# A decoder layer on one core: the context added by the output product, four context buffers, and feed-forward weights rounded at the attention's start

## The chip, the cores and the metric

The kernel runs on one core of a Trainium2 chip. The metric is the device time of one execution in microseconds; the figure is the median of 3 runs. The engines named below are TensorE (PE, its weight loads PEld), VectorE (DVE), ScalarE (ACT), GpSimd (POOL) and SyncE (SP, which only issues transfers here). TensorE's clock has two levels, 1.2 and 2.4 GHz; the profile gives the granted clock of a stretch as a share of the higher one.

## The reference, cut to what matters

The layer takes x of 16 tiles of 128 rows by 256 features and a context of the same shape, and adds three sublayers to x, each on a layer-normalised copy:

```
x = x + moe(layernorm(x))              # 8 experts, top 2, plus a shared expert
x = x + xattn(layernorm(x), ctx)       # below
x = x + ffn(layernorm(x))              # ternary weights, 8-bit rows

def xattn(input1, input2, ...):        # input2 is the context
    theta = theta_w @ input2 + theta_b
    phi   = phi_w @ input1 + phi_b
    p     = softmax(theta.T @ phi)
    g     = g_w @ input1 + g_b
    t     = p @ g
    h     = relu((t - mean(t)) * rsqrt(var(t) + eps) * gamma + beta)
    return out_w @ h + out_b + input2

def weight_quant(w):
    scale = 1.0 / clip(mean(abs(w)), 1e-5)
    return clip(round(w * scale), -1, 1) / scale
```

So the context is added to the attention's result, and each of the three feed-forward weights (256 by 1024 values each) needs the mean of its magnitudes before it can be rounded to -1, 0 or 1.

## The kernel before

The work is in three stages. The mixture of experts runs over 7 groups of 4 tiles (`groups`, `NGR` = 7; index `n` runs to 8, since a group is worked on in four consecutive steps: `ahead`, `here`, `back`, `last`). The attention runs over 8 pairs of tiles (`NP` = 8; step `p` runs from -1 to 9). In step `p` pair `p+1` is `ahead` (expert rows added, normalised), pair `p` is `here` (theta, phi, g, scores, softmax numerator), pair `p-1` is `back` (softmax division, transposes, the product with g), and pair `p-2` is `last` (layer norm, relu, output product, sum). The feed-forward stage is again a pipeline over the 8 pairs, and its first steps stand inside the attention's steps 6, 7 and 8 (`ffn_behind`).

Each engine has its own program, written out by hand in this order; an engine executes its instructions strictly in the order of the program, and semaphores tie the engines together. No scheduler moves anything. The names that the prediction's steps touch, with their lines:

- On DVE the expert rows of the pair ahead are added to x by L959 (four instructions a step, in two halves), the statistics of the pair ahead are L1070 to L1076, the row maxima of the scores are L1083 (two instructions), the scale for the normalisation is L1102, and the last pair's sum is L1113. The softmax's reciprocal is L1025.
- On ACT the normalised rows of the pair ahead are written by L1347. The time from one L1347 to the next is called a step's length below: step 3 is the time from the L1347 in step 2's program to the one in step 3's. The softmax exponentials are L1339, the division is L1304, and bias copies are L1310 and L1312.
- On PE theta is L1542, phi L1548, g L1557, the transposes of the softmax L1569, the scores L1580, the product with g L1590, the output product L1598, and the mixing of the statistics L1607.
- On POOL the context is added to x by L604 (one instruction a pair, semaphore `a_res`); L598 and L608 are small powers, and L521 issues the gathers of expert rows.
- On SP `load_ctx` (L444) loads the context of a pair into one of two halves of `ctx_sb`; pairs 2 to 7 wait for `a_theta` and `a_res` of the pair before.

The feed-forward weights lie in `digit_region` long before the attention. Their handling is spread over the attention: the magnitudes are summed on ACT (L1329) in steps 0, 1 and 2, one weight a step (`FFN_ABS_AT`); in step 3 TensorE adds the sums over the partitions (L1535) and DVE makes the scales (L743, L744, L1030); in steps 4, 5 and 6 one weight a step is scaled and rounded by DVE (`round_weights`, L749), brought to bf16 by ACT (`less_magic`, L1174), and clipped by DVE one step later (`clip_weights`, L755).

Of the kernel before, what the change touches and what calls it, by code (L numbers as in the profile page):

```python
# [24 lines left out]
P = 128  # L25
# [10 lines left out]
def decoder_layer(  # L36
# [33 lines left out]
    with ExitStack() as stack:  # L70
# [161 lines left out]
        ctx_sb = work_region.take([P, 2, 2, H])  # L232
# [30 lines left out]
        ffn_abs = fh[:, 0, :].bitcast(BF16)  # L263

        def as_half(ap):
# [35 lines left out]
        ctx_here = [sem("ctx_even"), sem("ctx_odd")]  # L301
# [4 lines left out]
         a_res, a_xout) = (  # L306
# [3 lines left out]
                "wo", "res", "xout"))  # L310
# [73 lines left out]
        FFN_ABS_AT = {0: 0, 1: 1, 2: 2}  # L384
        FFN_JOB_AT = {4: MOE_JOBS, 5: MOE_JOBS + 1, 6: MOE_JOBS + 2}
# [9 lines left out]
        def _(sp):  # L395
# [54 lines left out]
            load_ctx(0, 0)  # L450
            load_ctx(1, 1)
# [4 lines left out]
            with sp.Fori(1, NP // 2) as i:  # L456
                for q in range(2):
                    load_ctx(2 * i + q, q)
# [10 lines left out]
        def _(pool):  # L469
# [123 lines left out]
            for p in range(-1, NP + 2):  # L593
# [27 lines left out]
        def _(dve):  # L621
# [399 lines left out]
            for p in range(-1, NP + 2):  # L1021
# [31 lines left out]
                if p in FFN_JOB_AT:  # L1053
                    round_weights(FFN_JOB_AT[p])
# [67 lines left out]
        def _(act):  # L1122
# [73 lines left out]
            for n in range(NGR + 2):  # L1196
# [40 lines left out]
                for m in begun:  # L1237
                    less_magic(m)

# [57 lines left out]
            for p in range(-1, NP + 2):  # L1297
# [26 lines left out]
                if p in FFN_ABS_AT:  # L1324

                    i = FFN_ABS_AT[p]
# [332 lines left out]
```

## Time and profile before

| | |
|---|---|
| median of 3 runs | 332.67 us (332.55 to 332.74) |
| the profiled execution's own time | 332.65 us |
| its span, first to last instruction | 330.4 us |
| PE, DVE, ACT, POOL busy | 195.6, 222.8, 229.4, 144.2 us |
| mean granted TensorE clock | 0.739 |

The 2.25 us between the span and the profiled time lie around the program and are taken as fixed. No engine is busy for more than 69% of the span; the stages take turns at being limited by different engines, so the shares say little by themselves and the timeline of a stage has to be read. The attention's steps lie between about 127 and 228 us, the end of the mixture of experts before, and the feed-forward stage behind.

### The profile page before, as it was taken

To read this page: it belongs to the slowest core of one execution; us is meant where nothing else is said; L and a number is where in the kernel's file an instruction comes from. 1 tells how busy PE (TensorE), PEld (TensorE's weight loads), DVE (VectorE), ACT (ScalarE), POOL (GpSimd) and SP (SyncE) were. 2 spreads that over 40 slices of the span, in tenths; PEclk is the share of its full clock that TensorE was granted. 3 is DMA by queue.
4 is the path that set the end of the run, shared out by engine and by line. 5 is a ranking of instruction groups with operands and counts; after the bars stand their busy time and mean duration, and the time that the engine had idled before them with its cause. 6 is when DMAs were issued, how large, how long until landed. Compare 5 with 4: busy or idle time off the path is not lost. (4 is left out here: it accounts for less than half of the span.)

```text
span 330.4 us, 4210 instructions
## 1 busy us (share of the span) xinstructions
PE 195.6 (59%) x1099; PEld 116.8 (35%) x1106; DVE 222.8 (67%) x627; ACT 229.4 (69%) x499; POOL 144.2 (44%) x263
## 2 busy tenths in 40 slices
PE   0950540564564622698866973926456787777764
PEld 0220430343343411466543642513113444444443
DVE  4569627938889647547879898442748768787621
ACT  1578898698888823677967787433618879798971
POOL 5640276011001283866664523263073776767330
PEclk9995555556777855656998597657758989789957
DMA  6999684900051131335433500000000000000010
GB/s 190 348 346 313 171 226 117 380 5 0 6 168 64 64 95 34 105 86 96 64 73 69 83 2 1 0 1 0 2 0 0 33 18 32 33 19 32 16 49 32
DMA packets 24775, 27.87 MB, mean 84 GB/s; under 512 B 3888, under 2 KB 21808, under 8 KB 24752
## 3 DMA queue, kind: packets, MB, share of 16 engines
q1 hardware_dynamic: 22640, 21.81, 21.3%
q0 software_dynamic: 2112, 5.79, 9.1%
q8 instruction: 9, 0.15, 0.2%
q14 instruction: 14, 0.11, 0.1%
HBM read 21.79 MB, written 5.80 MB: 84 GB/s over the span
## 5 line engine op out<-in xcount | busy, mean ns | idle before, releaser
L1479 PE MATMUL bank<-row_region,work_region 128*128 128x512 bf16 x121 | 34.8, 434 | 6.6 <-DVE work_region L980 4.2
L1389 PE MATMUL bank<-ident,work_region 128*128 128x128 f32 x56 | 15.2, 447 | 38.1 <-ACT work_region L1135 38.1
L521 POOL DMA_INDIRECT raw_region<-expert_rows,tok_slot x32 | 31.2, 975 | 14.3 <-issue 8.1
L1251 ACT ACTIVATE work_region<-bank,work_region 128x512 f32<-128x512 f32 x32 | 21.9, 687 | 16.8 <-PE bank L1479 9.1
L980 DVE TENSOR_TENSOR work_region<-bank,work_region 128x512 f32<-128x512 f32 x32 | 22.0, 690 | 15.7 <-ACT work_region L1251 15.0
L515 POOL TENSOR_TENSOR m<-m,minus_half 128x4 f32<-128x4 f32 x7 | 8.0, 1149 | 49.0 <-DVE m L918 49.0
L1510 PE MATMUL bank<-row_region,work_region 128*128 128x256 bf16 x128 | 21.6, 325 | 8.4 <-DVE work_region L991 6.0
L1389 PEld LDWEIGHTS bank<-ident,work_region 128*128 128x128 f32 x56 | 8.0, 202 | 43.9 <-ACT work_region L1135 43.9
L1479 PEld LDWEIGHTS bank<-row_region,work_region 128*128 128x128 bf16 x128 | 13.1, 111 | 25.4 <-issue 14.5
L509 POOL DMA_INDIRECT work_region<-centred_rows,slot_tok x12 | 11.8, 980 | 21.6 <-DVE slot_tok L836 18.2
L1339 ACT ACTIVATE work_region<-bank,work_region 128x256 f32<-128x256 f32 x32 | 14.7, 472 | 8.8 <-DVE work_region L1083 8.8
L1257 ACT ACTIVATE work_region<-work_region,magic 128x1024 f32<-128x1024 f32 x16 | 19.6, 1230 | 1.2 <-POOL work_region L580 1.2
L985 DVE TENSOR_REDUCE work_region<-work_region 128x1 f32<-128x1024 f32 x16 | 19.5, 1216 | 0.3
L544 POOL TENSOR_TENSOR work_region<-x_sb,work_region 128x512 f32<-128x512 f32 x8 | 8.3, 1040 | 24.6 <-issue 19.8
L1510 PEld LDWEIGHTS bank<-row_region,work_region 128*128 128x128 bf16 x128 | 13.6, 112 | 14.4 <-DVE work_region L991 7.3
L998 DVE SCALAR_TENSOR_TENSOR work_region<-bank,work_region,x_sb 128x256 f32<-128x256 f32 x16 | 7.7, 481 | 14.6 <-PE bank L1510 14.6
L1304 ACT ACTIVATE work_region<-work_region 128x256 f32<-128x256 f32 x32 | 13.6, 500 | 5.0 <-DVE work_region L1025 5.0
L1135 ACT ACTIVATE work_region<-work_region,magic,m 128x256 f32<-128x256 f32 x28 | 14.6, 593 | 3.2 <-DVE m L724 3.2
L1262 ACT ACTIVATE work_region<-work_region 128x1024 bf16<-128x1024 f32 x16 | 16.7, 1046 | 0.0
L959 DVE SCALAR_TENSOR_TENSOR x_sb<-raw_region,tok_w,x_sb 128x256 f32<-128x256 f32 x32 | 16.4, 558 | 0.0
L1491 PE MATMUL bank<-ident_half,work_region 128*128 128x128 f16 x128 | 11.2, 237 | 8.7 <-ACT work_region L1257 8.7
L1212 ACT ACTIVATE work_region<-work_region,magic,m 128x128 f32<-128x128 f32 x28 | 11.5, 490 | 6.8 <-DVE m L886 6.8
(255 smaller groups left out, 611.6 us busy)
## 6 DMA issues: line engine op xcount, KB each, us to landing
digit_region<-in_L_ffn_w_dram SPq DMA_DIRECT2D x3, 1024.0 KB, 7.1
centred_rows<-row_region SPq DMA_DIRECT2D x1, 2080.0 KB, 15.6
x_sb<-in_x_dram SPq DMA_DIRECT2D x4, 512.0 KB, 7.6
digit_region<-in_x_by_feature_dram SPq DMA_DIRECT2D x4, 512.0 KB, 8.4
raw_region<-in_L_attn_Wg_dram SPq DMA_DIRECT2D x1, 2048.0 KB, 13.7
work_region<-in_ctx_dram SPq DMA_DIRECT2D x8, 256.0 KB, 2.7
out_dram<-work_region SPq DMA_DIRECT2D x16, 128.0 KB, 1.7
expert_rows<-raw_region SPq DMA_DIRECT2D x3, 512.0 KB, 3.2
```

What stands on the lines that cost most here:

```text
L521: nc.gpsimd.indirect_dma_start(yg[:, k, j, :], None, y_dram, bass.IndirectOffsetOnAxis(ap=tok_slot[:, k, j:j + 1], axis=0)).then_inc(yg_in ...
L959: nc.vector.scalar_tensor_tensor(out=x_sb[:, j, :], in0=yg[:, k, j, :], scalar=tok_w[:, k, j:j + 1], in1=x_sb[:, j, :], op0=ALU.mult, op1= ...
L980: nc.vector.tensor_tensor(fh[:, j % 4, i * HALF:(i + 1) * HALF], bank[2 * i + 1][:, :], fsg[:, i, :], ALU.mult).then_inc(f_h, 1)
L985: nc.vector.tensor_reduce(fu[:, j // 2 % 2, 1, j % 2:j % 2 + 1], fh[:, j % 4, :], AX.X, ALU.max, apply_absolute_value=True).then_inc(f_ama ...
L1135: nc.scalar.activation(qm[:, n % 2, t, :], xn[:, n % 2, t, :], ACT.Identity, bias=magic[:, 0:1], scale=m1[:, n % 2, 4, t:t + 1]).then_inc( ...
L1251: nc.scalar.activation(fsg[:, i, :], bank[2 * i][:, :], ACT.Silu, scale=fx[:, n % 2, 7, q:q + 1]).then_inc(f_sg, 1)
L1257: nc.scalar.activation(fh[:, j % 4, :], fh[:, j % 4, :], ACT.Identity, bias=magic[:, 2:3], scale=fu[:, j // 2 % 2, 8, j % 2:j % 2 + 1]).th ...
L1262: nc.scalar.activation(fsq[:, j % 2, :], fh[:, j % 4, :], ACT.Square, accum_out=fu[:, j // 2 % 2, 0, j % 2:j % 2 + 1]).then_inc(f_sq, 1)
L1339: nc.scalar.activation(p_sb[:, here % 2, b, c, :], bank[2 + b][:, c * H:(c + 1) * H], ACT.Exp, bias=nmax[:, b, c:c + 1], accum_out=rsum[:, ...
L1389: ins = nc.tensor.transpose(bank[4 + t // 2][:, c:c + P], qm[:, n % 2, t, k * P:(k + 1) * P], ident[:, :])
L1479: ins = nc.tensor.matmul(bank[2 * i + u][:, :], fqT[:, n % 2, q, k, :], up_q[u][:, k, i * HALF:(i + 1) * HALF], start=(k == 0), stop=(k == ...
L1510: ins = nc.tensor.matmul(bank[7][:, j % 2 * H:(j % 2 + 1) * H], fhT[:, j % 2, k * P:(k + 1) * P], down_q[:, k, :], start=(k == 0), stop=(k ...
```

## The change

The context is no longer added on POOL. TensorE adds it: the output product of a pair is preceded by a product of the identity with the context, in fp32, into the same bank, and the output product then accumulates on it. The two context buffers become four (two in `work_region`, two in `row_region`), and a load waits for the output product of the pair four before. The third part moves the feed-forward weights: the magnitudes are summed on ACT behind the last two steps of the mixture of experts (two weights at `n` = 7, one at `n` = 8), the total and the scales are made in step -1, two weights are rounded in step -1 and one in step 0, and the clips stand in steps 0 and 1. The output of the magnitudes' pass, which nobody reads, goes to `raw_region`.

```diff
-        ctx_sb = work_region.take([P, 2, 2, H])
+        ctx_pairs = work_region.take([P, 2, 2, H])
+        more_ctx_pairs = row_region.take([P, 2, 2, H])
+        ctx_of = [ctx_pairs[:, 0], ctx_pairs[:, 1], more_ctx_pairs[:, 0], more_ctx_pairs[:, 1]]
...
-        FFN_ABS_AT = {0: 0, 1: 1, 2: 2}
-        FFN_JOB_AT = {4: MOE_JOBS, 5: MOE_JOBS + 1, 6: MOE_JOBS + 2}
+        FFN_JOBS = range(MOE_JOBS, MOE_JOBS + 3)
+        FFN_JOBS_AT = {-1: FFN_JOBS[:2], 0: FFN_JOBS[2:]}
... (SP)
-            def load_ctx(p, q):
-                free(sp, a_theta, p - 1)
-                free(sp, a_res, p - 1)
-                sp.dma_start(ctx_sb[:, q, :, :], ctx_in[bass.ds(p * 2, 2)].rearrange("b p h -> p b h"))\
-                    .then_inc(ctx_here[q], 16)
+            def load_ctx(p):
+                free(sp, a_wo, p - 3)
+                sp.dma_start(ctx_of[p % 4], ctx_in[2 * p:2 * p + 2].rearrange("b p h -> p b h"))\
+                    .then_inc(ctx_here[p % 4], 16)
...
+            sp.wait_ge(e_f1, 2 * NGR)
+            for p in range(2, NP):
+                load_ctx(p)
... (POOL, step p)
-                if here is not None:
-
-                    pool.wait_ge(ctx_here[here % 2], 16 * (here // 2 + 1))
-                    pool.wait_ge(a_xln, here + 1)
-                    xp = x_sb[:, 2 * here:2 * here + 2, :]
-                    nc.gpsimd.tensor_tensor(xp, xp, ctx_sb[:, here % 2], ALU.add).then_inc(a_res, 1)
... (DVE, step p)
-                if p == max(FFN_ABS_AT) + 1:
+                if p == -1:
                     dve.wait_ge(fwtot_ps, 1)
                     weight_scales(bank[1][:, H + 4:H + 7], C_W, NCOL)
                     dve.wait_ge(wmean_done, 3)
                     link(nc.vector.reciprocal(winv[:, C_W:NCOL], wmean[:, C_W:NCOL]))
+                    for m in FFN_JOBS_AT[p]:
+                        round_weights(m)
...
-                if p in FFN_JOB_AT:
-                    round_weights(FFN_JOB_AT[p])
+                if p == 0:
+                    for m in FFN_JOBS_AT[p]:
+                        round_weights(m)
...
-                if p - 1 in FFN_JOB_AT:
-                    clip_weights(FFN_JOB_AT[p - 1])
+                for m in FFN_JOBS_AT.get(p - 1, ()):
+                    clip_weights(m)
...
-                    dve.wait_ge(a_res, last + 1)
... (ACT, end of step n of the mixture of experts)
+                for i in {NGR: (0, 1), NGR + 1: (2,)}.get(n, ()):
+                    act.wait_ge(fw_in, 48)
+                    act.wait_ge(wsum_done, C_W + i)
+                    nc.scalar.activation(ffn_abs[:, :], w_f[:, i, :], ACT.Abs,
+                                         accum_out=wsum[:, C_W + i:C_W + i + 1]).then_inc(wsum_done, 1)
... (PE, step p)
+                    free(pe, a_xout, 2 * last)
+                    if last == NP - 1:
+                        pe.wait_ge(a_tvar, NP)
+                    for b in range(2):
+                        nc.tensor.matmul(bank[7 - 2 * b][:, 0:H], ident[:, :], ctx_of[last % 4][:, b, :],
+                                         start=True, stop=False)
                     pe.wait_ge(a_relu, last + 1)
-                    free(pe, a_xout, 2 * last)
                     for b in range(2):
                         half = slice(b * L, b * L + L)
                         ins = nc.tensor.matmul(bank[7 - 2 * b][:, 0:H], out_w[half, :], relu_sb[half, :],
-                                               start=True, stop=True)
+                                               start=False, stop=True)
                     ins.then_inc(a_wo, 1)
```

The order on DVE, from the end of the mixture of experts into the attention's step -1, before:

```order
L946 MEMSET work_region 128x128
L949 MEMSET work_region 64x64 x2
L959 SCALAR_TENSOR_TENSOR x_sb<-raw_region,tok_w,x_sb 128x256 x4
L1070 BN_STATS work_region<-x_sb 128x6 x2
L1074 BN_AGGR work_region<-work_region 128x2 x2
L1076 TENSOR_SCALAR work_region<-work_region 128x2
L1102 SCALAR_TENSOR_TENSOR work_region<-work_region 128x2
```

And on DVE at the same place now (L955 is the L959 of before, `wmean`, `winv` and `digit_region` belong to the feed-forward weights):

```order
L942 MEMSET work_region 128x128
L945 MEMSET work_region 64x64 x2
L739 TENSOR_TENSOR wmean<-bank,inv_count 128x3
L740 TENSOR_SCALAR wmean<-wmean 128x3
L1026 RECIPROCAL winv<-wmean 128x3
L745 TENSOR_SCALAR digit_region<-digit_region,winv 128x2048 x2
L955 SCALAR_TENSOR_TENSOR x_sb<-raw_region,tok_w,x_sb 128x256 x4
L1069 BN_STATS work_region<-x_sb 128x6 x2
L1073 BN_AGGR work_region<-work_region 128x2 x2
L1075 TENSOR_SCALAR work_region<-work_region 128x2
L1101 SCALAR_TENSOR_TENSOR work_region<-work_region 128x2
```

The scales and two roundings now stand ahead of the first pair's expert rows and its statistics; the third rounding stands between the two halves of the expert rows of pair 1.

The order on PE in one of the full steps (here 7, where the last pair is 5) and the step behind it, before:

```order
L1580 MATMUL bank<-work_region 128x256 x4
L1590 MATMUL bank<-work_region 64x256 x4
L1598 MATMUL bank<-work_region,out_w 128x256 x2
L1607 MATMUL bank<-work_region 128x2
L1569 MATMUL bank<-ident,work_region 128x128 x8
L1590 MATMUL bank<-work_region 64x256 x4
```

And on PE at the same place now:

```order
L1576 MATMUL bank<-work_region 128x256 x4
L1586 MATMUL bank<-work_region 64x256 x4
L1594 MATMUL bank<-work_region,ident 128x256 x2
L1599 MATMUL bank<-work_region,out_w 128x256 x2
L1608 MATMUL bank<-work_region 128x2
L1565 MATMUL bank<-ident,work_region 128x128 x8
L1586 MATMUL bank<-work_region 64x256 x4
```

Two products (L1594) are new in each of the steps 2 to 9, between the product with g and the output product. They read the context and the identity, and so need nothing that the step computes.

## Rows read from the trace of the kernel before

**Rows 1.** The page: granted TensorE clock in tenths, 40 slices of the span.

```profile
PEclk9995555556777855656998597657758989789957
```

**Rows 2.** Windows, steps 1 and 3 to 7 of the attention.

```profile
core 0: us, PE busy (x) PEld busy (x) DVE busy (x) ACT busy (x) POOL busy (x), PEclk, DMA share, GB/s
139.50:149.87 10.37, 8.07 (x38) 5.63 (x38) 5.62 (x19) 8.45 (x23) 7.18 (x8) 0.67 0.41 87
160.21:169.64 9.43, 6.53 (x50) 4.17 (x49) 8.96 (x29) 6.60 (x19) 4.75 (x7) 1.00 0.42 67
169.64:180.59 10.95, 7.85 (x48) 5.29 (x47) 9.12 (x27) 8.71 (x22) 6.38 (x8) 0.84 0.47 74
180.59:191.54 10.95, 9.43 (x48) 6.13 (x47) 9.12 (x27) 8.61 (x23) 5.22 (x6) 0.69 0.46 72
191.54:201.89 10.35, 6.36 (x48) 3.99 (x47) 9.99 (x28) 8.60 (x23) 2.54 (x3) 1.00 0.01 2
201.89:217.15 15.26, 10.27 (x48) 6.34 (x47) 9.87 (x28) 6.94 (x21) 4.33 (x8) 0.63 0.00 1
```

**Rows 3.** Timeline: start us, duration, engine, line; last MoE group, attention's start.

```profile
123.28 0.69 ACT L1235 ACTIVATE work_region<-bank,magic 128x512 bf16<-128x512 f32 x1 [0.56 <-PE bank L1464]
...
126.86 1.67 DVE L959 SCALAR_TENSOR_TENSOR x_sb<-raw_region,tok_w,x_sb 128x256 f32<-128x256 f32 x4
...
130.78 1.09 ACT L1347 ACTIVATE work_region<-x_sb,work_region 128x256 f32<-128x256 f32 x2 [5.31 <-DVE work_region L1102]
```

**Rows 4.** Timeline: one pass that sums a weight's magnitudes; its total taken.

```profile
133.88 1.91 ACT L1329 ACTIVATE work_region<-digit_region 128x2048 bf16<-128x2048 f32 x1
...
135.69 0.20 ACT L1329 ACTIVATION_READ_ACCUMULATOR work_region<-digit_region 128x1 f32 x1
...
160.19 0.30 PEld L1535 LDWEIGHTS bank<-wsum,ones 128*128 128x128 f32 x2
...
161.57 0.18 DVE L1030 RECIPROCAL winv<-wmean 128x3 f32<-128x3 f32 x1
```

**Rows 5.** Timeline: rounding a weight on DVE (steps 4, 6), its second half on ACT.

```profile
173.99 1.89 DVE L749 TENSOR_SCALAR digit_region<-digit_region,winv 128x2048 f32<-128x2048 f32 x1
...
175.91 2.00 ACT L1174 ACTIVATE row_region<-digit_region,magic 128x2048 bf16<-128x2048 f32 x1 [0.33 <-DVE digit_region L749]
...
195.90 1.27 DVE L749 TENSOR_SCALAR digit_region<-digit_region,winv 128x2048 f32<-128x2048 f32 x1
```

**Rows 6.** Timeline of step 3: DVE and POOL.

```profile
162.64 1.89 DVE L959 SCALAR_TENSOR_TENSOR x_sb<-raw_region,tok_w,x_sb 128x256 f32<-128x256 f32 x2
...
162.97 1.28 POOL L604 TENSOR_TENSOR x_sb<-x_sb,work_region 128x512 f32<-128x512 f32 x1
...
167.11 1.29 DVE L1083 TENSOR_REDUCE work_region<-bank 128x2 f32<-128x512 f32 x2
...
169.52 0.88 DVE L1113 SCALAR_TENSOR_TENSOR x_sb<-bank,abias,x_sb 128x256 f32<-128x256 f32 x2
```

**Rows 7.** Timeline: DVE waits for the scores in step 1; TensorE's scores in step 5.

```profile
147.04 1.29 DVE L1083 TENSOR_REDUCE work_region<-bank 128x2 f32<-128x512 f32 x2 [2.14 <-PE bank L1580]
...
186.10 2.08 PE L1580 MATMUL bank<-work_region 64*128 64x256 f32 x8
```

**Rows 8.** Timeline: product nearest in shape to the new one, at both clocks.

```profile
126.88 1.12 PE L1542 MATMUL bank<-work_region,theta_w 128*64 128x256 f32 x4 [1.83 <-DVE work_region L949]
...
180.64 0.65 PE L1542 MATMUL bank<-work_region,theta_w 128*64 128x256 f32 x4
```

**Rows 9.** Groups by line: clips of the rounded weights on DVE; total us, mean ns.

```profile
L755 DVE TENSOR_SCALAR row_region<-row_region 128x2048 bf16<-128x2048 bf16 x3 | 2.1, 688 | 0.1
```

**Rows 10.** Timeline: scores in steps 3 and 7; output product in step 8.

```profile
164.37 1.14 PE L1580 MATMUL bank<-work_region 64*128 64x256 f32 x8
...
209.20 2.08 PE L1580 MATMUL bank<-work_region 64*128 64x256 f32 x8
...
224.97 1.23 PE L1598 MATMUL bank<-work_region,out_w 64*128 64x256 f32 x4
```

More of the change, by code:

```diff
@@ L262, in decoder_layer @@
         fo = work_region.take([P, 4, H])
-        ffn_abs = fh[:, 0, :].bitcast(BF16)
+        raw_region.at = 12 * H
+        ffn_abs = raw_region.take([P, KH * F], BF16)
         def as_half(ap):
@@ L300, in decoder_layer @@
         fw_in, fwtot_ps, aw_in = sem("fw_in"), sem("fwtot_ps"), sem("aw_in")
-        ctx_here = [sem("ctx_even"), sem("ctx_odd")]
+        ctx_here = [sem(f"ctx_here{q}") for q in range(4)]
         (a_x, a_mv, a_var, a_rstd, a_nmr, a_xln, a_theta, a_phi, a_thsb, a_phsb, a_g, a_gsb, a_s, a_max, a_exp,
          a_rinv, a_pn, a_pT, a_pTsb, a_tx, a_row, a_st, a_stps, a_tvar, a_trstd, a_h1, a_h2, a_relu, a_wo,
-         a_res, a_xout) = (
+         a_xout) = (
             sem("a_" + n) for n in (
@@ L309, in decoder_layer @@
                 "exp", "rinv", "pn", "pT", "pTsb", "tx", "row", "st", "stps", "tvar", "trstd", "h1", "h2", "relu",
-                "wo", "res", "xout"))
+                "wo", "xout"))
         (f_mean, f_c, f_far, f_f1, f_a, f_qm, f_t1, f_qT, f_up, f_sg, f_h, f_sq, f_amax, f_f2, f_hm, f_t3,
@@ L442, in _ @@
                     sp.dma_start(dst[rows_at, :], src).then_inc(aw_in, 16)
-            def load_ctx(p, q):
-                free(sp, a_theta, p - 1)
-                free(sp, a_res, p - 1)
-                sp.dma_start(ctx_sb[:, q, :, :], ctx_in[bass.ds(p * 2, 2)].rearrange("b p h -> p b h"))\
-                    .then_inc(ctx_here[q], 16)
-            load_ctx(0, 0)
-            load_ctx(1, 1)
+            def load_ctx(p):
+                free(sp, a_wo, p - 3)
+                sp.dma_start(ctx_of[p % 4], ctx_in[2 * p:2 * p + 2].rearrange("b p h -> p b h"))\
+                    .then_inc(ctx_here[p % 4], 16)
+            load_ctx(0)
+            load_ctx(1)
             for g in range(XG):
@@ L455, in _ @@
                              y_st[:, g % 2, :, :]).then_inc(y_out[g], 16)
-            with sp.Fori(1, NP // 2) as i:
-                for q in range(2):
-                    load_ctx(2 * i + q, q)
+            sp.wait_ge(e_f1, 2 * NGR)
+            for p in range(2, NP):
+                load_ctx(p)
             for j in range(NT):
@@ L1323, in _ @@
                     nc.scalar.activation(relu_sb[:, :], h_sb[:, :], ACT.Relu).then_inc(a_relu, 1)
-                if p in FFN_ABS_AT:
-                    i = FFN_ABS_AT[p]
-                    act.wait_ge(fw_in, 48)
-                    act.wait_ge(wsum_done, C_W + i)
-                    nc.scalar.activation(ffn_abs[:, :], w_f[:, i, :], ACT.Abs,
-                                         accum_out=wsum[:, C_W + i:C_W + i + 1]).then_inc(wsum_done, 1)
-                if p in FFN_JOB_AT:
-                    less_magic(FFN_JOB_AT[p])
+                for m in FFN_JOBS_AT.get(p, ()):
+                    less_magic(m)
                 if here is not None:
@@ L1532, in _ @@
                 _ahead, here, back, last = pairs_at(p)
-                if p == max(FFN_ABS_AT) + 1:
+                if p == -1:
                     pe.wait_ge(wsum_done, NCOL)
@@ L1537, in _ @@
                 if here is not None:
-                    pe.wait_ge(ctx_here[here % 2], 16 * (here // 2 + 1))
+                    pe.wait_ge(ctx_here[here % 4], 16 * (here // 4 + 1))
                     free(pe, a_phsb, here)
@@ L1542, in _ @@
                         ins = nc.tensor.matmul(bank[0][b * L:b * L + L, 0:H], theta_w[:, :],
-                                               ctx_sb[:, here % 2, b, :], start=True, stop=True)
+                                               ctx_of[here % 4][:, b, :], start=True, stop=True)
                     ins.then_inc(a_theta, 1)
```

## The prediction, made before the changed kernel ran

> **What bounds the kernel now.** I read the page's line of the granted clock first, then the attention in windows of one step each, then the timeline around three places: the attention's start, a full step, and steps 7 and 8. The page's clock line is to show that TensorE's clock goes up and down between its two levels all through the attention, which is slices 15 to 27 [rows 1]. The windows show what a step costs and with which clock: 10.37 us in step 1 at 0.67, 9.43 in step 3 at 1.00, 10.95 in steps 4 and 5 at 0.84 and 0.69, 10.35 in step 6 at 1.00, and 15.26 in step 7 at 0.63, which is taken to its follower's L1025 since no L1347 ends it [rows 2]. The DVE column next to them says who is the limit. In steps 3 to 6 DVE is busy for 8.96 of 9.43, 9.12 of 10.95 twice and 9.99 of 10.35 us; in step 1 only for 5.62 of 10.37. So from step 3 on DVE nearly fills the step at a high clock, and at the low clock a step lasts over 10 us whatever DVE does: in step 1 it waits 2.14 us for the scores [rows 7].
>
> The attention's start is a serial chain on DVE. ACT ends its last group at 123.97 (123.28 + 0.69), DVE begins with the first pair's expert rows at 126.86, and ACT waits 5.31 us for DVE before its first normalised rows at 130.78 [rows 3]. The chain from L959 to L1347 is thus 3.92 us, and nothing else can start the pipeline.
>
> **The change part by part.**
>
> *The magnitudes.* A pass is 1.91 us and ends with its accumulator read at 135.89, 2.01 us after its start [rows 4]. Three of them from 123.97 end at 130.0. They fill ACT's wait, and cost ACT nothing; the table load that follows ends before DVE is ready. The three passes that leave steps 0 to 2 gave nothing to wait for: in step 1 DVE waits for TensorE [rows 7]. I count 0 there.
>
> *The scales.* From TensorE's weight load at 160.19 to the end of the reciprocal at 161.75 it is 1.56 us [rows 4]. With 0.1 for the signal from ACT, DVE has the scales at 131.7. DVE would have started L959 at 126.86; it is blocked behind this wait, with everything that feeds the pipeline. On PE the same sums hold back pair 0's theta, which nobody needs before phi.
>
> *Two roundings ahead of the first pair.* L749 took 1.27 us in step 6 and 1.89 in step 4 [rows 5]. The longer ones lay beside POOL's addition, which is gone, so I take 1.27: 131.7 + 2.54 = 134.25, against 126.86. The start is 7.4 us late; at 1.89 each it would be 8.6, and if the signals cost nothing 7.3. I take **+7.5**. The POOL gathers of pair 2 stand behind the first pair's power and move with it; the second halves on ACT (2.00 us each [rows 5]) run from 133.0 to about 137, beside DVE's 3.92 us, and end before L1347 at 138.3. The third rounding stands in step 0, where DVE waits for g, and its second half takes the place of a pass of the same length: 0. The clips (0.69 each [rows 9]) fall into waits for the exponentials in step 0, or beside the slow TensorE in step 1: 0, and up to 0.7 if not.
>
> *What leaves DVE in steps 3 to 6.* Step 3 loses the scales (about 0.8 of them on DVE). It also loses POOL's addition of 1.28 us, beside which L959's half took 1.89 us, where both halves together took 1.67 in step -1: 1.0 [rows 3, 6]. 9.43 - 0.8 - 1.0 = 7.6 us is DVE's floor for any of these steps. The Trainium skill, "SBUF — State Buffer", section "Who interferes with whom", says that a DVE instruction with two inputs in SBUF and a GpSimd instruction that reads SBUF exclude each other for a whole instruction; by that rule the 1.0 comes back wherever the two met, and the row of 1.89 agrees. TensorE's busy time in step 3 was 6.53 at the high clock [rows 2], 7.2 with the new products. As three engines would then be near 7.5 and wait for one another, I take 8.3 a step as long as the clock is high. Steps 3 to 6 lasted 9.43 + 10.95 + 10.95 + 10.35 = 41.68 us: 4 x 8.3 = 33.2 gives **-8.5**; at 7.9 it would be -10.1.
>
> *At the low clock.* In step 5 the scores end at 188.18 (186.10 + 2.08 [rows 7]), and from the start of L1083 to the next L1347 it is 2.53 us (167.11 to 169.64 [rows 2, 6]). 190.7 less the step's start at 180.59 is 10.1 us, so a low step gives back only 0.85 of 10.95 and 0.2 of 10.35. The gain hangs on the clock.
>
> *Which clock.* Step 3 had 1.00 with TensorE busy 69% of the step; the clock fell in step 4, behind an idle stretch of TensorE in which DVE was late with L1113 at 169.52 [rows 2, 6]. With steps of 8.3 us and 7.2 busy it is at 87%, with no such stretch. The Trainium skill, "TensorE: Matmul & The Clock Gate", Part 1, says that the clock is throttled by default and that activity releases it; by that rule shorter steps hold it up, and steps 4 to 7 get the high level. The clock dropping in spite of this is a rival below.
>
> *Step 7.* It ran at 0.63; its scores took 2.08 us where step 3's took 1.14 [rows 10]. Three such blocks (g, transposes, scores) stand before its end: 3 x 0.94 = 2.8, and one clip of 0.69 leaves DVE [rows 9], less 0.65 for the new product. I take **-2.7**; only the clip and a little less if the clock is low: -0.4.
>
> *The new products.* Two fp32 products of 256 columns a pair, each in two passes as theta is: 0.65 us at the high clock, 1.12 at the low one [rows 8]. Their weights are 128 wide instead of 64, so up to 1.3. In steps 3 to 7 they stand where TensorE waited for the statistics, or are in the 7.2 above. In step 2 they push theta by 0.1. In step 8 the product with g, the output product of 1.23 us (low clock) and L1113 follow one another on the path [rows 10]: **+1.1**. In step 9 they run while TensorE waits for relu, even with the new wait for `a_tvar`, which comes before it: 0. Nothing else queued behind them there is earlier than relu.
>
> *Four buffers and loads.* A load of the context is waited for by nobody in the trace of before; the pairs come two steps ahead now at least. 0 both ways.
>
> Sum: +7.5 + 0.1 - 8.5 - 2.7 + 1.1 = -2.5. The profiled execution took 332.65 us, span and 2.25 us around it, and stands 0.02 under the median. 332.65 - 2.5 = 330.15, and I say **330.2 us**.
>
> **The rivals.**
>
> *The clock falls as before.* For it: in the attention before the high level never held for more than about two of the page's slices, some 16 us [rows 1], and steps 1 and 2 stay slow. Against it: the density above. Then step 3 gives 1.4, step 4, half low, 1.9 (10.95 less 9.0, between 7.9 and 10.1), step 5 0.85, step 6 0.2, step 7 0.4, together 4.8 against 8.7 of cost: +3.9, 336.5 us. The change is slower from the point where the clock is low in two of the five steps 3 to 7, since each low step takes back about 1.8 us (10.1 - 8.3).
>
> *It falls once.* One step at 10.1 and step 7 half: +1.8 + 1.3 on the forecast: 333.3 us, no change.
>
> *Steps 1 and 2 get the high clock too, and steps run at DVE's floor.* Step 2 would give up to 2, the others 0.4 each: 330.2 - 3 = about 327 us. For it: the clock in step 1 was 0.67, so it was up for a third of it. Against it: nothing in steps 0 and 1 is denser than before.
>
> *The change doesn't do what it says*, so that the weights' work is not on the path at the start: this would need an earlier end of the magnitudes, but ACT has no room before 123.97 in its order. I give it nothing of its own.
>
> **How the numbers follow.** Forecast 50%, clock as before 25%, one fall 15%, the faster one 10%. A difference of 0.2% (0.7 us) is what a measurement here can tell from none. Of the forecast's 50 I count 45 faster, 3 the same and 2 slower, of the one fall's 15 I count 3, 5 and 7, the 25 of the second are slower and the last 10 faster: faster 0.58, same 0.08, slower 0.34. The forecast's own range is 328.5 to 332. The costs' bounds (start 7.3 to 8.6, low-clock steps to all gains) reach 327 to 337; cutting the outer tenth on each side leaves 328.0 to 336.2.
>
> **What would show it.** L1347's first start at 138.3 instead of 130.78 (the start); steps 1 and 2 still near 10.3 us; steps 3 to 6 near 8.3 us with a granted clock of 1.00; L959 at 0.87 a half with no 1.89; no wait of ACT longer than 1 us in those steps; in step 8 the new product at 1.1 us between the product with g and the output product. The prediction is wrong if the clock in steps 4 to 7 is at 0.5 for long, or if the first L1347 starts much before or after 138.3.

## The result, and the profile after

The change makes the kernel slower by a little. The median of 17 runs is 334.25 us (330.25 to 337.36), against 330.12 us (328.87 to 332.74) in 17 runs of the kernel before beside them; the ratio is 1.0079, with an interval of 1.0045 to 1.0113. Ratios here leave out a kernel's runs over 1.5% above its fastest, medians do not, so the two differ where runs spread. The forecast said 330.2 us and faster. The time lies in its range; the sign is wrong.

The profiled execution of the changed kernel was the fastest of its 17 (330.25 us, span 328.4), the one of before near the top of its range (332.65). Held against each other, these two show a gain that the medians don't have. For the accounts below both kernels were therefore profiled once more, as `before_again` and `after_again`; those two executions lie near their own medians (331.41 against 331.73, 333.33 against 333.10). The page of the changed kernel, its first profile:

```profile
PE 198.8 (61%) x1138; PEld 118.2 (36%) x1138; DVE 217.5 (66%) x627; ACT 229.3 (70%) x499; POOL 135.4 (41%) x255
...
PEclk9995555565777855556978989967658897799779
...
POOL raw_region L523 9%; DMA raw_region<-expert_rows,tok_slot 5%; PE bank L1475 4%; DMA x_sb<-in_x_dram 3%; PE bank L1385 3%; ACT work_region L1133 2%; PE bank L1506 2%; ACT work_region L1254 2%; PE bank L1435 2%; ACT work_region L1265 2%; ACT raw_region L1192 2%; DVE work_region L976 2%; DVE work_region L981 1%; DVE m L716 1%; ACT work_region L1210 1%
```

The clock line still goes up and down through the attention, as in [rows 1]. POOL is busy for less (135.4 us, 144.2 before), yet its gathers of expert rows, L523 (L521 before), now head the chain that ended last.

The lines of the changed kernel: L1343 is the L1347 of before, L955 the L959, L745 the L749, L1075 the L1076, L1048 the L1050, L600 and L604 are POOL's small powers L598 and L608, and L1594 is the new product. The windows of the attention's steps 1 to 7 in it, which answer to [rows 2] (columns as there):

```profile
146.41:156.72 10.31, 7.87 (x38) 5.50 (x38) 5.57 (x20) 6.41 (x20) 5.70 (x7) 0.64 0.25 52
156.72:166.48 9.76, 7.38 (x52) 4.68 (x51) 7.08 (x25) 6.63 (x22) 5.77 (x7) 1.00 0.47 71
166.48:177.28 10.80, 10.36 (x52) 6.73 (x51) 7.37 (x26) 6.84 (x22) 5.94 (x7) 0.68 0.53 65
177.28:185.47 8.19, 7.30 (x52) 4.59 (x51) 7.28 (x26) 6.50 (x19) 3.82 (x5) 1.00 0.60 88
185.47:195.43 9.96, 8.93 (x52) 5.91 (x51) 7.26 (x26) 6.78 (x21) 4.50 (x6) 0.83 0.54 81
195.43:202.96 7.53, 7.09 (x51) 4.44 (x51) 7.11 (x25) 6.51 (x22) 1.25 (x2) 1.00 0.13 36
202.96:214.35 11.39, 7.54 (x52) 4.78 (x52) 8.63 (x26) 6.83 (x21) 3.08 (x7) 1.00 0.00 1
```

Every full step now has DVE busy for 7.1 to 7.4 us, where it was 9 to 10. Step 6 lasts 7.53 us, as short as that allows. But steps 3 and 5 still ran at 0.68 and 0.83, and step 2, at the full clock, took 9.76 us with no engine busy for more than 7.38. Something other than a full engine holds it, and it shows in a wait of DVE in that step:

```profile
160.66 0.58 POOL L600 TENSOR_TENSOR work_region<-work_region,minus_half 128x1 f32<-128x1 f32 x1
161.28 0.48 DVE L1048 SCALAR_TENSOR_TENSOR work_region<-bank,work_region 128x256 f32<-128x256 f32 x1 [2.32 <-POOL work_region L600]
```

DVE waits 2.32 us for a power of 0.58 us. What kept that power is told with the experiments.

The account by the two second profiles (before 329.2 us of span, changed 331.5), in us. The first stretch runs from the start of ACT's last instruction in the mixture of experts (L1233, L1235 before) to the start of the first L1343 (L1347 before):

| stretch | before | changed | difference | forecast |
|---|---|---|---|---|
| ACT's last instruction of the experts to the first L1343 | 7.52 | 14.48 | +6.96 | +7.5 |
| steps 0 to 2 | 28.09 | 28.82 | +0.73 | +0.1 |
| steps 3 to 6 | 42.21 | 36.91 | -5.30 | -8.5 |
| step 7 | 15.32 | 13.18 | -2.14 | -2.7 |
| step 8 to the end | 113.20 | 114.03 | +0.83 | +1.1 |
| sum | 206.34 | 207.42 | +1.08 | -2.5 |

That instruction started at 122.86 and 124.08 in these two, and between 122.75 and 124.10 in all 17 profiles, whichever the kernel (the changed kernel's first profile: 123.20, the first of before: 123.28). That 1.2 us is scatter of a stage that the change doesn't touch. The first pair of profiles gives the same picture: start +6.97, steps 3 to 6 -5.20, step 7 -3.87. The stretches of the table explain +1.1 us. The medians of the first comparison stand 4.1 us apart and its ratio gives 2.6; where the rest lies, no pair of profiles shows.

### The profile page after: what moved, and what is told of

Its sections match the earlier page's. It is cut to its first block, busy times and chain, and to the rows that moved or that the text cites. A ratio compares the mean times of both kernels' runs of the same rounds, so it can differ in the third digit from the quotient of the medians.

```text
span 328.4 us, 4220 instructions
## 1 busy us (share of the span) xinstructions
PE 198.8 (61%) x1138; PEld 118.2 (36%) x1138; DVE 217.5 (66%) x627; ACT 229.3 (70%) x499; POOL 135.4 (41%) x255
## 4 chain that ended last, share of the span: by engine, by line
PE 19%; issue 19%; POOL 18%; DVE 18%; ACT 15%; DMA 9%; SPq 1%; POOLq 0%; DVEq 0%; ACTq 0%
POOL raw_region L523 9%; DMA raw_region<-expert_rows,tok_slot 5%; PE bank L1475 4%; DMA x_sb<-in_x_dram 3%; PE bank L1385 3%; ACT work_region L1133 2%; PE bank L1506 2%; ACT work_region L1254 2%; PE bank L1435 2%; ACT work_region L1265 2%; ACT raw_region L1192 2%; DVE work_region L976 2%; DVE work_region L981 1%; DVE m L716 1%; ACT work_region L1210 1%
## 5 line engine op out<-in xcount | busy, mean ns | idle before, releaser
L1475 PE MATMUL bank<-row_region,work_region 128*128 128x512 bf16 x128 | 37.5, 445 | 4.9 <-DVE work_region L976 4.0
L523 POOL DMA_INDIRECT raw_region<-expert_rows,tok_slot x32 | 32.5, 1016 | 18.5 <-issue 9.6
L1506 PE MATMUL bank<-row_region,work_region 128*128 128x256 bf16 x128 | 20.5, 313 | 7.5 <-DVE work_region L987 5.1
L604 POOL TENSOR_TENSOR work_region<-work_region,minus_half 128x2 f32<-128x2 f32 x8 | 5.7, 708 | 28.1 <-DVE work_region L1075 28.1
L1487 PE MATMUL bank<-ident_half,work_region 128*128 128x128 f16 x128 | 10.3, 226 | 9.4 <-ACT work_region L1260 9.4
```

The source lines that it names most:

```text
L523: nc.gpsimd.indirect_dma_start(yg[:, k, j, :], None, y_dram, bass.IndirectOffsetOnAxis(ap=tok_slot[:, k, j:j + 1], axis=0)).then_inc(yg_in ...
L1475: ins = nc.tensor.matmul(bank[2 * i + u][:, :], fqT[:, n % 2, q, k, :], up_q[u][:, k, i * HALF:(i + 1) * HALF], start=(k == 0), stop=(k == ...
L1506: ins = nc.tensor.matmul(bank[7][:, j % 2 * H:(j % 2 + 1) * H], fhT[:, j % 2, k * P:(k + 1) * P], down_q[:, k, :], start=(k == 0), stop=(k ...
```

## The experiments

Where TensorE is "kept busy" below, it runs small bf16 products of 128 columns ahead of a wait, into a part of a bank that phi overwrites.

**The two halves of the change, each alone.** `before_again` and `after_again` are the two kernels unchanged.

> The kernel before once more, for a second profile of it and for the spread. Theory A (the time of one execution depends on where TensorE's clock is high in the attention, which differs from one execution to the next): the median lies near 330, the attention's steps have other clocks than in the first profile, and steps 4 to 6 differ by a microsecond or more between the two profiles. Theory B (the profile shown is typical): 332.6 us and the same clock in each step.

> The changed kernel once more, for a second profile. Theory A: about 334 us, with two or three of the steps 3 to 7 at the low clock (10 to 11 us each) where the first profile had 10.80, 8.19, 9.93, 7.56. Theory C (the time is lost outside the attention, in the feed-forward stage): steps as in the first profile and a feed-forward stage longer than 100.5 us by 3 us or more.

The kernel before, run as a rival of itself, gave 331.73 us against 330.33, a ratio of 1.0038 (0.9999 to 1.0077): a comparison of this size can't tell 0.4% from nothing. The changed kernel gave 333.10 us, 1.004 (0.9992 to 1.0088), which is no more than before gave against itself. So the slowdown of the whole change rests on the first comparison, and it is small.

`only_weights` has the weights' part of the diff and leaves the context on POOL; `only_ctx` is the reverse:

```diff
 only_weights, from the kernel before
-        FFN_ABS_AT = {0: 0, 1: 1, 2: 2}
-        FFN_JOB_AT = {4: MOE_JOBS, 5: MOE_JOBS + 1, 6: MOE_JOBS + 2}
+        FFN_JOBS = range(MOE_JOBS, MOE_JOBS + 3)
+        FFN_JOBS_AT = {-1: FFN_JOBS[:2], 0: FFN_JOBS[2:]}
...
```

> The kernel before with only the feed-forward weights' work moved; POOL still adds the context, two buffers. Theory D (the late start is the loss): first normalised rows 6.9 us later, steps 3 to 6 shorter by at most 1 us each where the clock is low, so 3 to 5 us slower than before. Theory E (the new products are the loss): about 2 us faster than before, since DVE has 0.8 to 1.9 us less in each of five steps.

> The changed kernel with the feed-forward weights' work put back into steps 0 to 7; TensorE adds the context, four buffers. Theory D: DVE's steps lose the 1.0 us beside POOL's addition in some steps, step 8 pays 1.1 to 2.1 us: within 1 us of before. Theory E: 3 to 4 us slower than before, since the products take 1.1 us at the high and 2.1 at the low clock in every step.

The weights alone: 334.89 us, ratio 1.0145 (1.0085 to 1.0205), clearly slower. Its start is 14.48 us behind the last group, as in the whole change. The context alone: 328.92 us, 0.9969 (0.9933 to 1.0006), a little faster or the same. The loss is in the weights' part.

**The products, the start and step 8.** `no_product` leaves the context out of the result: the two products are dropped, the output product starts its bank.

```diff
-                    for b in range(2):
-                        nc.tensor.matmul(bank[7 - 2 * b][:, 0:H], ident[:, :], ctx_of[last % 4][:, b, :],
-                                         start=True, stop=False)
...
-                                               start=False, stop=True)
+                                               start=True, stop=True)
```

> The changed kernel without the two new products of a pair; the context is then not added at all. It prices them. If they cost what the profile says on the path (2.1 us in step 8, 1.1 to 2.1 in some of the steps 2 to 7): 3 to 6 us faster than the changed kernel, near 329. If TensorE's extra work helps by keeping its clock high: at most 2 us faster, with lower granted clocks in steps 2 to 7.

331.01 us, 1.0035 (0.9994 to 1.0076). The medians stand 2 to 3 us under the changed kernel's, the ratios 0.2 to 1.5 us (1.004 and 1.0079 less 1.0035): on the whole the products cost about 3 us at the most. Its mean granted clock over 12 runs was 0.734, against 0.745 in `after_again`, so this may be their price less what they give back by the clock.

`late_scales` keeps the magnitudes early but puts the scales behind the first pair's L1101 (and lets TensorE's g of pair 0 wait for them), and rounds one weight in each of steps 0, 1 and 2:

```diff
-        FFN_JOBS_AT = {-1: FFN_JOBS[:2], 0: FFN_JOBS[2:]}
+        FFN_JOBS_AT = {0: FFN_JOBS[:1], 1: FFN_JOBS[1:2], 2: FFN_JOBS[2:]}
...
```

> The changed kernel with the scales taken behind the first pair's statistics in step -1 and one weight rounded in each of steps 0, 1 and 2. Theory D (the late start is the loss): the first normalised rows start at about 131.5 instead of 137.7 to 138.6, steps 3 to 7 stay as short as in the changed kernel, so about 6 us faster than it, near 327. Rival: the steps get longer again by what the start wins, since they are bound by TensorE and its clock: 330 or more.

328.88 us, 0.9973 (0.9929 to 1.0017). The first pair's normalised rows start 8.18 us behind the last group instead of 14.48, now set by ACT, whose three passes and the table load end just there. So 6.3 us are won at the start, but only 2 to 3.5 us on the whole by the ratios (1.004 and 1.0079 against 0.9973). Steps 2 and 3 lasted 11.42 and 11.36 us in its trace, an execution near the top of its range (332.14), and 10.74 and 11.52 in the trace of `late_step8` below, near its median; `after_again` had 8.95 and 9.07. A rounding stands in step 2, and step 3 ran at 0.59 and 0.58. Which of the two took how much was not separated.

`late_step8` is `late_scales` with the last pair's product ahead of the product with g in step 8:

```diff
+                    if p == NP:
+                        free(pe, a_xout, 2 * last)
+                        for b in range(2):
+                            nc.tensor.matmul(bank[7 - 2 * b][:, 0:H], ident[:, :], ctx_of[last % 4][:, b, :],
+                                             start=True, stop=False)
...
-                    for b in range(2):
+                    for b in range(2 if p != NP else 0):
```

> The kernel with late scales, and in step 8 alone the new product stands ahead of the product with g, where TensorE waits 2.8 us for DVE. If it is on the path where it stood: 1 to 2.1 us faster than with late scales alone. If the wait for statistics behind it absorbs it: no difference.

326.59 us, 0.9894 (0.9848 to 0.9939): 2.3 us less for one moved pair of instructions. TensorE in step 8 of `late_scales` (start us, us, line; in brackets the idle time ahead and who ended it):

```profile
216.03 1.92 PE L1564 MATMUL bank<-ident,work_region 128*128 128x128 f32 x8 [3.20 <-ACT work_region L1304]
220.82 1.98 PE L1585 MATMUL bank<-work_region 128*64 128x256 f32 x8 [2.88 <-DVE work_region L1041]
222.73 2.07 PE L1593 MATMUL bank<-row_region,ident 128*128 128x256 f32 x4
224.73 1.23 PE L1598 MATMUL bank<-work_region,out_w 64*128 64x256 f32 x4
```

and in `late_step8`:

```profile
214.75 1.91 PE L1564 MATMUL bank<-ident,work_region 128*128 128x128 f32 x8 [3.20 <-ACT work_region L1304]
217.40 2.05 PE L1585 MATMUL bank<-row_region,ident 128*128 128x256 f32 x4 [0.73 <-issue]
219.45 1.98 PE L1590 MATMUL bank<-work_region 128*64 128x256 f32 x8
221.36 0.95 PE L1603 MATMUL bank<-work_region,out_w 64*128 64x256 f32 x4
```

The product of 2.05 us goes into the idle time in which TensorE waited for DVE, and the stretch from the transposes to the end of the output product falls from 9.93 to 7.56 us. Of these 2.37 us, 0.28 are the output product's, 0.95 us in place of 1.23; the rest is the moved product.

`late8_busy` is `late_step8` with TensorE kept busy: 20 small products ahead of phi in step 0 and 2 in the later steps, 8 ahead of the mixing of the statistics up to step 1 and 6 later.

```diff
+            def keep_busy(n):
+                for _ in range(n):
+                    nc.tensor.matmul(bank[0][:, H:H + P], ones_bf[:, :], ones_bf[:, :], start=True, stop=True)
...
+                    keep_busy(20 if p < 1 else 2)
                     pe.wait_ge(a_xln, here + 1)
```

> The same, with products nobody reads (bf16, 128 columns) ahead of TensorE's waits for the normalised rows (20 in step 0, 2 in the later steps) and for the statistics (8 in step 1, 6 later). Clock theory (a step of the attention is about 8 us at the high clock and over 10 at the low one, and idle time of TensorE brings the low one): granted clock near 1.00 in steps 1 to 7, steps of 8 to 8.5 us, 5 us or more faster than without them. Rival (the steps are as long for another reason, a chain through DVE and ACT): same time or up to 2 us slower by the added work.

324.72 us (319.53 at a mean clock of 0.791, 327.83 at 0.752), 0.973 (0.9611 to 0.9848). In its trace steps 2 and 4 to 7 ran at 1.00, steps 1 and 3 did not. What stands ahead of their falls:

```profile
141.37 0.65 PE L1546 MATMUL bank<-work_region,phi_w 128*64 128x256 f32 x4 [3.32 <-ACT work_region L1340]
...
161.33 0.38 PE L1619 MATMUL bank<-work_region 128*128 128x2 f32 x2 [2.28 <-DVEq L1089]
```

The slow step 1 (0.67, from 140.22) has an idle stretch of 3.32 us around its start, the slow step 3 (0.68, from 161.60) one of 2.28 us just ahead of it; the scores take 2.08 us in step 1 and 1.14 in step 2.

**The clock, with more small products.** `after_busier` and `before_busier` are the two kernels with `keep_busy` ahead of phi (50 products in step 0 of the changed kernel, 20 in that of before; 36 in step 1, else 2) and ahead of the statistics (8 in step 1, 16 in step 2, else 6). `late8_busier` is `late8_busy` with these numbers (20 in step 0) and the second and third rounding both in step 1.

> The changed kernel with products nobody reads (bf16, 128 columns) ahead of TensorE's waits: 50 in step 0 and 36 in step 1 before the normalised rows, 2 in the later steps; 8, 16 and then 6 before the statistics. Clock theory (the failing step of the prediction is that the high clock holds by itself): clock near 1.00 in steps 1 to 7, steps 3 to 6 together near the forecast's 33 us, start still 7 us late, time 328 to 330, 3 to 5 us under the changed kernel. Rival (steps of 10 us come from waits between the engines): no gain.

> The kernel before with such products (20 and 36, then 2; 8, 16, then 6). If DVE is the limit of its steps 3 to 6, a higher clock gives only what the low steps had over DVE's 9 to 10 us: at most 2 us, steps 3 to 6 near 40 us. If the clock is the limit of the kernel before too: 4 us or more.

> Late scales, product early in step 8, the third weight rounded in step 1 instead of 2, and products nobody reads as in the two others (20 and 36, then 2; 8, 16, then 6). In the version before this one step 1 ran at 0.67 behind an idle stretch of TensorE of 3.3 us and step 3 at 0.68 behind one of 2.3 us. Clock theory: these two steps come down from 10.4 and 10.8 to about 8.3 us, total 318 to 321. Rival: the clock falls all the same, total 324.

`after_busier`: 331.16 us, 1.0002 (0.9964 to 1.004). `before_busier`: 332.06 us, 0.9995 (0.9957 to 1.0034), with 43.19 us in steps 3 to 6, where 40 were expected. `late8_busier`: 322.13 us, 0.9714 (0.9663 to 0.9764). `after_busier` is the decisive one: its ratio is 0.4 to 0.8% under the changed kernel's two, and no more. Its clock was 1.00 in every step from 3 to 7, and these are its steps 3 to 6:

```profile
166.67:176.35 9.68, 8.96 (x77) 5.99 (x73) 7.41 (x26) 6.72 (x21) 5.14 (x6) 1.00 0.64 101
176.35:185.93 9.58, 7.69 (x58) 4.90 (x54) 7.29 (x26) 6.63 (x19) 5.14 (x6) 1.00 0.51 85
185.93:195.36 9.43, 8.04 (x60) 5.14 (x59) 7.27 (x26) 6.63 (x22) 4.12 (x5) 1.00 0.51 87
195.36:202.89 7.53, 7.30 (x54) 4.55 (x54) 7.11 (x25) 6.51 (x21) 1.25 (x2) 1.00 0.02 8
```

Three steps of 9.4 to 9.7 us at the full clock with DVE busy for 7.3 to 7.4, then one of 7.53. The column that changes is POOL's: 5.14, 5.14 and 4.12 us, then 1.25, when no gathers are left. One round of it (DVE and POOL):

```profile
164.05 0.17 DVE L1075 TENSOR_SCALAR work_region<-work_region 128x2 f32<-128x2 f32 x1
...
164.30 0.70 POOL L604 TENSOR_TENSOR work_region<-work_region,minus_half 128x2 f32<-128x2 f32 x1 [2.87 <-DVE work_region L1075]
...
165.39 1.02 POOL L523 DMA_INDIRECT raw_region<-expert_rows,tok_slot  x1 [0.39 <-issue]
...
169.22 0.95 POOL L523 DMA_INDIRECT raw_region<-expert_rows,tok_slot  x1 [0.30 <-issue]
170.20 0.58 POOL L600 TENSOR_TENSOR work_region<-work_region,minus_half 128x1 f32<-128x1 f32 x1
170.81 0.48 DVE L1048 SCALAR_TENSOR_TENSOR work_region<-bank,work_region 128x256 f32<-128x256 f32 x1 [1.46 <-POOL work_region L600]
...
173.39 0.17 DVE L1075 TENSOR_SCALAR work_region<-work_region 128x2 f32<-128x2 f32 x1
```

It is a loop over two engines. DVE's L1075 releases POOL's power L604; behind it on POOL stand four gathers, 4.81 us from the first one's start to that of what follows them; behind these the power L600, for which DVE's L1048 waits, 1.46 us here; and behind L1048 on DVE, 2.58 us later, the next L1075. 0.25 + 1.09 + 4.81 + 0.61 + 2.58 = 9.34 us from one L1075 to the next. The shortest such round with gathers and the small power in it took 9.12 us in all the traces here, at either clock. A single step, cut at L1343, can be shorter: step 4 took 8.19 us and step 5 of `after_again` 8.43, each behind a step that the low clock had stretched to over 10.4.

The gathers bring a second wait, which the sum above doesn't hold. Ahead of its next gathers POOL's program waits until the rows of the pair before have landed, and in the next round they landed late:

```profile
175.32 1.02 POOL L523 DMA_INDIRECT raw_region<-expert_rows,tok_slot  x1 [0.97 <-DMA raw_region<-expert_rows,tok_slot]
```

That round took 9.93 us. In step 2 of the same trace this wait was 3.43 us, DVE then waited 5.29 us for the power, and the step took 13.27 us, which gave back what steps 0 and 1 had won by the high clock (7.50 and 7.35 us).

**The gathers moved ahead.** POOL stands idle while DVE makes the scales and rounds. In `after_busier`:

```profile
137.59 0.73 POOL L604 TENSOR_TENSOR work_region<-work_region,minus_half 128x2 f32<-128x2 f32 x1 [11.80 <-DVE work_region L1075]
```

So the gathers of two more pairs are issued there, and each later step's come two pairs ahead of where they were (in the kernels with the late scales, one pair). This takes away both waits, that for the issue and that for the landing; the two were not priced apart:

```diff
             pool.sem_inc(y_here, 1)
+            gather(2)
+            gather(3)
...
-                if p + 3 < NP:
-                    gather(p + 3)
+                if p + 5 < NP:
+                    gather(p + 5)
```

> The changed kernel with POOL's gathers of pairs 2 and 3 issued ahead of the attention, where POOL waits for the late start, and every later gather two steps earlier; no gathers are left in steps 3 to 7. If the gathers ahead of the small power (L600) are the hidden limit of steps 3 to 5: these steps reach 7.6 to 8.3 us where the clock is high and stay near 10.5 where it is low, 1 to 3 us faster than the changed kernel. If the clock alone is the limit: no change.

> The same with the products nobody reads. Both limits taken away: steps 2 to 6 at 7.5 to 8.5 us with the clock at 1.00, where without the earlier gathers they took 13.27, 9.68, 9.58, 9.43 and 7.53 us; 5 us or more under the 331.2 of that kernel. If the gathers are not the limit: 331.

`after_gathers`: 327.47 us, 0.990 (0.986 to 0.994). With this alone the changed kernel is faster than before, and 4.6 to 5.9 us under the changed kernel by the ratios, where 1 to 3 were expected. `after_busier_gathers`: 323.43 us, 0.978 (0.9735 to 0.9824), 7.3 us under `after_busier` by the ratios. Its steps 3 to 6:

```profile
162.56:172.03 9.47, 8.30 (x64) 5.26 (x63) 7.28 (x26) 6.75 (x21) 3.96 (x5) 1.00 0.58 101
172.03:179.58 7.55, 6.98 (x53) 4.34 (x50) 7.14 (x26) 6.51 (x19) 1.25 (x2) 1.00 0.03 10
179.58:187.25 7.67, 7.67 (x60) 4.99 (x59) 7.25 (x26) 6.62 (x22) 1.25 (x2) 1.00 0.14 36
187.25:194.94 7.69, 7.69 (x61) 5.01 (x60) 7.27 (x26) 6.62 (x22) 1.25 (x2) 1.00 0.12 35
```

The long steps end exactly two pairs earlier, with POOL at 1.25 us. Steps 3 to 6 sum to 32.38 us, where the forecast had 33.2. In step 4 the power (L602 in this kernel) now waits for DVE, not DVE for it:

```profile
173.37 0.55 POOL L602 TENSOR_TENSOR work_region<-work_region,minus_half 128x1 f32<-128x1 f32 x1 [3.35 <-DVE work_region L1037]
```

> The fastest version so far (late scales, product early in step 8, busy TensorE), with pair 2's gathers ahead of the attention and the later ones one step earlier. Gathers in steps 2 to 4 still, but out of step 5: 1 to 4 us under its 322.1. If they are no limit: no change.

> Late scales and product early in step 8, no busy products, gathers one step earlier. With the clock left to itself: 0 to 2 us under 326.6, since low-clock steps hide POOL's gathers.

`late8_busier_gathers`: 317.17 us, 0.9617 (0.9562 to 0.9671). `late8_gathers`, the same without any small products: 319.52 us, 0.9596 (0.9548 to 0.9643); its eight runs lie in two groups, 315.8 to 318.0 and 321.0 to 323.2. By the medians the two stand 4.2% and 3.5% under the kernel before, and they are not told apart. For the second a gain of at most 2 us on `late_step8` was expected, since steps at the low clock would hide the gathers; it was 7 us by the medians. So the gathers cost time without the small products too. The step lengths of the first's trace are 9.04, 9.03, 7.53 and 7.68 us in steps 3 to 6.

## Why the prediction was wrong, by its own steps

**The start: right.** Forecast +7.5 us, measured +6.97 and +6.96 from ACT's last group. The chain came as written (DVE, changed kernel):

```profile
131.20 0.18 DVE L1026 RECIPROCAL winv<-wmean 128x3 f32<-128x3 f32 x1
131.42 2.48 DVE L745 TENSOR_SCALAR digit_region<-digit_region,winv 128x2048 f32<-128x2048 f32 x2
133.82 1.66 DVE L955 SCALAR_TENSOR_TENSOR x_sb<-raw_region,tok_w,x_sb 128x256 f32<-128x256 f32 x4
```

The scales were ready at 131.38 where 131.7 stood in the sum, and the first expert rows followed the start of the two roundings by 2.40 us instead of 2.54.

**Steps 0 to 2, +0.1: right in the sum** within 0.7 us (+0.73, and -0.62 in the first pair). The single steps scattered more: step 1 took 10.31 and 11.13 us in the two profiles of the changed kernel, step 2 9.76 and 8.95, where both were to stay near 10.3.

**"I take 8.3 a step as long as the clock is high": the step that failed.** Steps 3 to 6 gave 5.2 to 5.3 us, not 8.5, and this is 3.2 of the 3.6 us between the sum's -2.5 and the measured +1.08. The floor of DVE was taken rightly (7.6; step 6 took 7.53 in the changed kernel). But 8.3 came from three engines' busy time and not from a chain, and POOL and its gathers were left out of it. With the clock at 1.00 and the loop in place, steps 3 to 6 took 9.68 + 9.58 + 9.43 + 7.53 = 36.22 us, 5.5 less than before's 41.68. So with the loop in place the high clock didn't bring the missing gain back in these steps, and moving the gathers besides did (32.38). The sign that ACT would wait for no more than 1 us in them failed as well: in the changed kernel it waited 1.66 to 2.45 us in each of steps 3 to 5.

**"The POOL gathers of pair 2 stand behind the first pair's power and move with it": true, and taken as free.** POOL's L604 starts at 136.71 in the changed kernel, after 11.81 us of idleness; its counterpart in before at 129.76. The four gathers behind it, and each later group, one a step, keep their place in the order: the idle time took none of them, and they stand in the steps that were to be short. That such a group holds a power was to be seen in the trace of before. There, in step 4, POOL and DVE:

```profile
172.00 0.95 POOL L521 DMA_INDIRECT raw_region<-expert_rows,tok_slot  x1 [0.30 <-issue]
172.97 0.58 POOL L598 TENSOR_TENSOR work_region<-work_region,minus_half 128x1 f32<-128x1 f32 x1
...
173.59 0.48 DVE L1050 SCALAR_TENSOR_TENSOR work_region<-bank,work_region 128x256 f32<-128x256 f32 x1 [1.47 <-POOL work_region L598]
```

A small power starts as soon as the fourth gather ends, and DVE waits 1.47 us for it, in a step for which the forecast took 8.3 us. In step 3, from which I took the floor of 7.6, the power had no such wait: it started at 162.42, 0.88 us after the gathers' end. I had read the one step with gathers in which the loop didn't bind.

**"With steps of 8.3 us and 7.2 busy ... no such stretch", the clock at 1.00 in steps 3 to 7: wrong.** In both profiles of the changed kernel the clock was low for a part of these steps (0.68 and 0.83 in steps 3 and 5; 0.67, 0.81 and 0.87 in steps 4, 6 and 7). That was the rival "it falls once", priced at 333.3 us, 0.65 above the 332.65 of before. The measured difference lies above that, +4.1 us by the first comparison's medians and +2.6 by its ratio. The Trainium skill, "TensorE: Matmul & The Clock Gate", Part 1, says that activity releases the throttle. The runs agree in the mean: the added products raised the granted clock of the changed kernel from 0.745 to 0.773, the mean over 12 runs each. What I drew from it was too much. Not every step became as dense as forecast while POOL held them, and density was not all: step 4 of the changed kernel ran with TensorE busy for 7.30 of 8.19 us and never idle for more than 0.45, and the clock fell behind it all the same, early in step 5:

```profile
179.94 1.04 PE L1565 MATMUL bank<-ident,work_region 128*128 128x128 f32 x8
...
185.21 0.38 PE L1608 MATMUL bank<-work_region 128*128 128x2 f32 x2 [0.45 <-DVEq L1097]
...
188.25 1.92 PE L1565 MATMUL bank<-ident,work_region 128*128 128x128 f32 x8
```

The idle stretch that the prediction put ahead of the fall in step 4 of before was there (2.23 us, to 169.38), but what ended it was DVE's statistics, not L1113, which started at 169.52.

**The new products: the term was too small.** The row taken was theta's, 0.65 and 1.12 us. L1594 took 1.13 us at the high clock in six steps, and at the low one (changed kernel, step 8):

```profile
222.17 2.08 PE L1594 MATMUL bank<-row_region,ident 128*128 128x256 f32 x4
```

At the low clock one of these four instructions, with 128 rows and weights 128 wide, is thus 0.52 us, where those of half the size on either side are 0.28 (theta, 128*64, 1.12 for four), 0.26 (scores, 64*128, 2.08 for eight) and 0.31 (output product, 64*128, 1.23 for four). The columns are 256 in all of them. The new products cost nearly twice theta's at either level, not "up to 1.3". A nearer row stood in the trace of before, the transposes, whose weights fill the same 128 by 128:

```profile
218.29 1.97 PE L1569 MATMUL bank<-ident,work_region 128*128 128x128 f32 x8 [3.72 <-ACT work_region L1304]
```

That is 0.25 us for 128 columns, and an estimate from it for four instructions of 256 columns is 2.0 us. In step 8 the new products put 2.01 us between the product with g and the output product, where +1.1 was forecast; `late_step8` took 2.3 us back. The whole stretch from step 8 to the end grew by only 0.8 us in both pairs of profiles; what gave back the other 1.2 us was not looked for.

**L959 at 0.87, no 1.89: right.** The halves of L955 in steps 2 and 3 of the changed kernel took 0.86 or 0.87 us, and its 32 instructions 13.8 us together, against 16.4 in before. The Trainium skill, "SBUF — State Buffer", "Who interferes with whom", says that a DVE instruction with two inputs in SBUF contends with a GpSimd instruction that reads SBUF. The traces agree: with POOL's addition gone no half took longer than 0.93 us, and in `only_weights`, which keeps the addition, four halves partly beside it took 1.48 or 1.49 us and one 1.89.

**Step 7: right.** -2.14 and -3.87 against -2.7.

## What to carry to other kernels

When a change shortens a step, look for the loop that will bound it: follow each engine's order once round, the least busy one too, and add what stands between its small instruction and the one that waits for it; busy time shows no such loop. Where a change makes an engine wait that issues transfers, move the transfers into that wait, since they hold up what stands behind them in every later, shorter step. And profile each kernel near its median before an account is made, since one execution of each can show the wrong sign.

## What the runs showed of the hardware that I had not expected

An indirect gather of POOL's mostly held its queue for 0.94 to 1.02 us (at times longer, up to 2.47), with 0.30 us to the next, also in the kernels that issue it two steps earlier; four of them put 4.81 us between one small power and the next.

The time of one and the same kernel on one core scatters by 1 to 2%, with the clock: the 12 runs of `after_again` go from 329.45 us at a mean granted clock of 0.753 to 335.62 at 0.737, though not in strict order (330.99 at 0.749, 334.39 at 0.748). Why the clock falls in step 3 of one run and in step 4 of another stays open. In `before_busier` the small products held it at 1.00 in steps 1 and 2, and step 1 fell to 7.97 us, but steps 3 and 5 ran at 0.57 and 0.59 all the same, and the time stayed.
